# Attention stages paired as slots 1 and 2, then 0 and 3; far queries scaled from the near queries' bank

## The diff under test

The order of the stages changes: blocks of slots (1, 2) and then (0, 3), where it was (1, 0) and then (3, 2). The second FFN takes slots 1 and 2 as its first chunk and slots 0 and 3 as its second. The far queries of three of the four head groups are no longer projected: the near queries' bank is read a second time and multiplied by rel_emb[16]. Projections move to other places among the experts, and the seventh is made inside the last expert's turn and no longer behind it.

```diff
+            if what == FAR:
+                return                                   # attn_pe_project: no matmuls
-            pe.matmul(bank[b], wa_hi[:, w, g, :], t_lo[:, cols], start=False, stop=True).then_inc(a["pr_full"], 1)
-            reader[b] = (a["pr_done"], i + 1)
+            pe.matmul(bank[b], wa_hi[:, w, g, :], t_lo[:, cols], start=False, stop=True).then_inc(a["pr_full"], uses)
+            reader[b] = (a["pr_done"], i + uses)         # uses = 2 for NEAR, else 1
...
+            if PROJ[i][0] == FAR:                        # attn_act_project
+                act.activation(pr_hi[:, i % PBUF, :], bank[proj_bank(i)], ACT.Identity, scale=far_neg[:],
+                               bias=c1[:, K1["qbias"]]).then_inc(a["pr_hi"], 1)
...
+            if what == FAR:                              # attn_dve_project
+                dve.scalar_tensor_tensor(out=QF[:, g, :], in0=src, scalar=rel[:, CLIP:CLIP + 1], in1=hi,
+                                         op0=ALU.mult, op1=ALU.add).then_inc(a["pr_done"], 1)
...
-            PROJ += [(KEY_ODD, g), (FAR, g), (NEAR, g)]
+            PROJ += [(KEY_ODD, g), (NEAR, g), (FAR, g)]
-        BEHIND = range(6, EVEN)
+        BEHIND, LOWERED_BEHIND = range(7, EVEN), range(6, EVEN)
-        PROJ_BANKS = (7, 6, 7, 6, 7, 6, 7, 4, 5, 7, 4, 6, 5)
+        PROJ_BANKS = (7, 6, 6, 7, 6, 6, 7, 4, 4, 7, 4, 6, 5)
...
-        STAGES = [(g, s) for slots in ((1, 0), (3, 2)) for pair in range(GROUPS // 2)
+        STAGES = [(g, s) for slots in ((1, 2), (0, 3)) for pair in range(GROUPS // 2)
                   for g in (2 * pair, 2 * pair + 1) for s in slots]
...
-        CHUNKS = {1: ((0, TPC), (TPC, TPC)), 2: ((0, QS // 2), (QS // 2, QS // 2))}
+        CHUNKS = {1: ((0, TPC), (TPC, TPC)), 2: ((1, QS // 2), (0, QS // 2))}
+        TILE_STEP = {(2, 0): 1, (2, 1): 3}
...
-                        if e >= 5:                       # ffn_pe, before the last expert's down product
-                            attn_pe_project(pe, 2 * (e - 5))
+                        if e in (5, 6):
+                            attn_pe_project(pe, {5: 0, 6: 3}[e])
...
-                    if c and n == 1 and e >= 5:          # behind it
-                        attn_pe_project(pe, 2 * (e - 5) + 1)
+                    if c and n == 1 and e in (5, 7):
+                        for i in {5: (1,), 7: (4, 6)}[e]:
+                            attn_pe_project(pe, i)
...
-            for i in BEHIND:                             # attention_dve
-                if i == BEHIND[-1]:
+            for i in LOWERED_BEHIND:
+                if i == LOWERED_BEHIND[-1]:
                     attn_dve_input(dve, 1)
                 attn_dve_project(dve, i)
```

More of the change, by code:

```diff
@@ L56, in columns @@
     return out, at
-K1, K1_ALL = columns(("ident", P), ("qlo", 1), ("klo", 1), ("klo0", 1), ("qbias", 1),
+K1, K1_ALL = columns(("ident", P), ("qlo", 1), ("klo", 1), ("klo0", 1), ("qbias", 1), ("qneg", 1),
                      ("kbias", 1), ("pad", 1), ("order", EXPERTS), ("head", 4), ("shift", 320), ("neg", P))
@@ L80, in consts @@
     c[:, K1["qbias"]] = 1.0 * (r == 26)[:, None]
+    c[:, K1["qneg"]] = -1.0 * ((r >= HD) & (r < 2 * HD))[:, None]
     klo = 1.0 * ((r == 24) | (r == 25)) - ((r >= 2 * HD) & (r < 3 * HD))
@@ L160, in build @@
         A, A0 = sb("A", [P, BAND]), sb("A0", [P, BAND])
+        far_neg = sb("far_neg", [P, 1])
         sq_far, rel_diff, keep = sb("sq_far", [P, 1]), sb("rel_diff", [P, CLIP]), sb("keep", [P, 1])
@@ L254, in pe_blank, with dve_layer_norm @@
                 pe.matmul(bank[3][:, 0:TILES * PAIR], blank[:, 0:P], blank, start=True, stop=True)
-        def dve_layer_norm(dve, t0, tiles, xn_ready, root_by_pool=False):
-            ts = slice(t0, t0 + tiles)
-            for t in range(t0, t0 + tiles):
+        def dve_layer_norm(dve, t0, tiles, xn_ready, root_by_pool=False, step=1):
+            ts = slice(t0, t0 + step * (tiles - 1) + 1, step)
+            for t in range(t0, t0 + step * tiles, step):
                 ins = dve.bn_stats(bn[:, t, :], X[:, t, :])
             yield from gap(dve, ins)
-            for t in range(t0, t0 + tiles):
+            for t in range(t0, t0 + step * tiles, step):
                 ins = dve.bn_aggr(mv[:, t, :], bn[:, t, :])
@@ L287, in dve_layer_norm, with pool_root @@
                 yield
-        def pool_root(pool, t0, tiles):
-            ts = slice(t0, t0 + tiles)
+        def pool_root(pool, n, c):
+            ts = tiles_of(n, c)
             pool.wait_ge(s_guess, 1)
@@ L303, in pool_root, with pe_transpose_tiles @@
                     pool.wait_ge(s_root_step, step + 1)
-        def pe_transpose_tiles(pe, b, t0, tiles, xn_ready, seen, tr_full):
+        def pe_transpose_tiles(pe, b, t0, tiles, xn_ready, seen, tr_full, step=1):
             wait_bank(pe, b)
@@ L308, in pe_transpose_tiles @@
                 pe.wait_ge(xn_ready, seen + k + 1)
-                ins = pe.matmul(bank[b][:, P * k:P * (k + 1)], xn[:, t0 + k, :], ident, start=(k == 0), stop=True,
+                ins = pe.matmul(bank[b][:, P * k:P * (k + 1)], xn[:, t0 + step * k, :], ident, start=(k == 0), stop=True,
                                 is_transpose=True, skip_group_check=True)
@@ L390, in dve_fold_bias_lo, with step_of @@
                                      op0=ALU.mult, op1=ALU.subtract).then_inc(s_b2, 1)
-        CHUNKS = {1: ((0, TPC), (TPC, TPC)), 2: ((0, QS // 2), (QS // 2, QS // 2))}
+        CHUNKS = {1: ((0, TPC), (TPC, TPC)), 2: ((1, QS // 2), (0, QS // 2))}
+        TILE_STEP = {(2, 0): 1, (2, 1): 3}
         def tiles_of(n, c):
             t0, tiles = CHUNKS[n][c]
-            return slice(t0, t0 + tiles)
+            step = step_of(n, c)
+            return slice(t0, t0 + step * (tiles - 1) + 1, step)
+        def step_of(n, c):
+            return TILE_STEP.get((n, c), 1)
         def tokens_of(n, c):
-            t0, tiles = CHUNKS[n][c]
-            return slice(P * t0, P * (t0 + tiles))
+            return slice(P * (normed(n, c) - CHUNKS[n][c][1]), P * normed(n, c))
         def width_of(n, c):
@@ L447, in pe_ffn_transposes @@
             b = INPUT_BANKS[n, c][0]
-            pe_transpose_tiles(pe, b, t0, tiles, F[n]["xn_ready"], normed(n, c) - tiles, F[n]["tr_full"])
+            pe_transpose_tiles(pe, b, t0, tiles, F[n]["xn_ready"], normed(n, c) - tiles, F[n]["tr_full"], step_of(n, c))
             reader[b] = (F[n]["xnT_ready"], c + 1)
@@ L479, in route_rows @@
                 for k in range(tiles):
-                    ins = pe.matmul(bank[7][0:PAIR, P * k:P * (k + 1)], route_pair[:, t0 + k, :], ident_bf[:],
+                    ins = pe.matmul(bank[7][0:PAIR, P * k:P * (k + 1)], route_pair[:, t0 + step_of(n, c) * k, :], ident_bf[:],
                                     start=(k == 0), stop=True, skip_group_check=True)
@@ L707, in ffn_act @@
                             attn_act_input(act, 0)
-                        if e >= 5:
-                            attn_act_project(act, 2 * (e - 5))
-                            attn_act_project(act, 2 * (e - 5) + 1)
+                        for i in {5: (0, 1, 2), 6: (3,), 7: (4, 5, 6)}.get(e, ()):
+                            attn_act_project(act, i)
             if n == 1:
@@ L806, in add @@
                     dve.wait_ge(f["added"], q)
[L807 to L811, removed]
+                    for k in range(tiles):
+                        t = t0 + step_of(n, c) * k
+                        dve.wait_ge(s_last_tile[k], 1)
+                        dve.scalar_tensor_tensor(out=X[:, t, :], in0=bank[6 + k][:, P * k:P * (k + 1)],
+                                                 scalar=route[:, t, e:e + 1], in1=X[:, t, :],
+                                                 op0=ALU.mult, op1=ALU.add).then_inc(s_last_added[k], 1)
                     return
@@ L816, in add @@
                 for k in range(tiles):
-                    ins = dve.scalar_tensor_tensor(out=X[:, t0 + k, :], in0=bank[4 + e % 2][:, P * k:P * (k + 1)],
-                                                   scalar=route[:, t0 + k, e:e + 1], in1=X[:, t0 + k, :],
+                    t = t0 + step_of(n, c) * k
+                    ins = dve.scalar_tensor_tensor(out=X[:, t, :], in0=bank[4 + e % 2][:, P * k:P * (k + 1)],
+                                                   scalar=route[:, t, e:e + 1], in1=X[:, t, :],
                                                    op0=ALU.mult, op1=ALU.add)
@@ L822, in add_bias @@
             def add_bias(c, e):
-                t0, tiles = CHUNKS[n][c]
-                Xc = X[:, t0:t0 + tiles, :]
+                tiles = CHUNKS[n][c][1]
+                Xc = X[:, tiles_of(n, c), :]
                 dve.wait_ge(f["b2_full"], c + 1)
@@ L874, in ffn_dve @@
                             dve.wait_ge(a["x_added"], LAST_BLOCK + 1)
-                            norm = dve_layer_norm(dve, *CHUNKS[2][1], F[2]["xn_ready"], root_by_pool=True)
```

(50 more changed lines are left out.)

## The program it belongs to

```python
x = x + 0.5 * ffn(layernorm(x))      # top-2 mixture of 8 experts, 128 -> 512 -> 128, then W_out
x = x + attn(layernorm(x))           # 16 heads of 8, causal
x = x + 0.5 * ffn(layernorm(x))
# attn, x is (4, 1024, 128):
a_k = rel_emb[clip(|i - j|, 0, 16)]                  # a factor for each distance
scores = where(causal, -inf, einsum(q, k) * a_k)
ctx = softmax(scores / sqrt(8)) @ v;  out = ctx @ Wo + bo
```

## Baseline

| | |
|---|---|
| runs | 269.8, 270.12, 290.09 us; median 270.12 us |
| profiled execution | 271.87 us; span of its slowest core (core 1) 270.0 us |
| cores | 266.5 to 270.0 us, mean granted clock 0.987 to 1.000 |
| busy, share of the span | PE 94%, DVE 84%, ACT 74%, POOL 31% |
| chain that ended last | PE 77%, DVE 12%, DMA 6%, ACT 3%, issue 2% |

### One profiled run, no edit

How to read it: one execution, slowest core, us unless ns; L and a number is a source line. 1 busy time by engine, 2 the same in 40 slices (tenths; PEclk the granted TensorE clock), 3 DMA queues, 4 the chain that set the end, 5 groups by cost and what they waited for, 6 DMA issues and landing times.

```text
span 270.0 us, 7744 instructions; the slowest of 8 cores (266.5 to 270.0 us)
## 1 busy us (share of the span) xinstructions
PE 253.3 (94%) x3018; PEld 190.3 (70%) x3018; DVE 226.6 (84%) x677; ACT 200.8 (74%) x377; POOL 82.6 (31%) x104
## 2 busy tenths in 40 slices
PE   7789999999999999997899798969999999999995
PEld 4467777776677766854567575747777768989995
DVE  3669999888899999998967879897878847988975
ACT  2499898789999899877486446444666879979981
POOL 7013312000032006627999624333334200500000
PEclk9989999999999999999999999997999999999999
DMA  6895000000000000000000000000000000000000
GB/s 161 197 326 237 2 1 2 0 2 2 1 2 0 4 2 0 4 0 0 2 4 1 2 4 0 2 2 0 4 2 2 2 1 2 2 1 2 22 2 19
DMA packets 2915, 6.94 MB, mean 26 GB/s; under 512 B 320, under 2 KB 1216, under 8 KB 2880
## 3 DMA queue, kind: packets, MB, share of 16 engines
q1 hardware_dynamic: 2880, 6.45, 7.9%
HBM read 6.19 MB, written 0.26 MB: 24 GB/s over the span
## 4 chain that ended last, share of the span: by engine, by line
PE 77%; DVE 12%; DMA 6%; ACT 3%; issue 2%; SPq 1%; DVEq 0%; ACTq 0%
PE PS L565 8%; PE PS L567 7%; PE PS L568 7%; PE PS L527 7%; PE PS L1376 7%; PE PS L528 7%; PE PS L529 7%; DMA stage_km<-w 6%; PE PS L1358 5%; PE PS L1361 4%; PE PS L1322 3%; PE PS L355 2%; PE PS L1325 2%; PE PS L1319 2%; DVE shared L1491 2%; DVE mxp L1483 2%
## 5 line engine op out<-in xcount | busy, mean ns | idle before, releaser
L686 ACT ACTIVATE shared<-PS,par 128x512 f32<-128x512 f32 (+1 forms) x128 | 72.1, 591 | 8.7 <-PE PS L529 7.2
L799 DVE TENSOR_TENSOR mid_lo<-shared,mid_hi 128x512 bf16<-128x512 f32 (+1 forms) x96 | 68.8, 722 | 8.9 <-ACT mid_hi L689 3.3
L1404 ACT ACTIVATE PT<-PS 128x512 f32<-128x512 f32 x80 | 45.1, 596 | 32.5 <-PE PS L1361 19.9
L565 PE MATMUL PS<-weights,mid_hi 128*128 128x128 bf16 x376 | 64.6, 219 | 0.0
L568 PE MATMUL PS<-weights,mid_lo 128*128 128x128 bf16 x376 | 64.5, 219 | 0.0
L567 PE MATMUL PS<-weights,mid_hi 128*128 128x128 bf16 x376 | 64.5, 219 | 0.0
L689 ACT ACTIVATE mid_hi<-PS,par 128x512 bf16<-128x512 f32 x64 | 46.0, 719 | 0.0
L527 PE MATMUL PS<-t_hi,weights 128*128 128x256 bf16 (+1 forms) x124 | 40.8, 329 | 1.0 <-ACT shared L686 0.7
L528 PE MATMUL PS<-t_lo,weights 128*128 128x256 bf16 (+1 forms) x124 | 40.5, 327 | 0.0
L529 PE MATMUL PS<-t_hi,weights 128*128 128x256 bf16 (+1 forms) x124 | 40.4, 326 | 0.0
L565 PEld LDWEIGHTS PS<-weights,mid_hi 128*128 128x128 bf16 x376 | 36.8, 98 | 2.1
(11 more groups left out here) (186 smaller groups left out, 471.4 us busy)
## 6 DMA issues: line engine op xcount, KB each, us to landing
stage_km<-w SPq DMA_DIRECT2D x6, 512.0 KB, 10.6
stage_km<-w SPq DMA_DIRECT2D x4, 256.0 KB, 4.8
par<-p SPq DMA_DIRECT2D x1, 904.5 KB, 10.3
X<-x SPq DMA_DIRECT2D x2, 256.0 KB, 7.2
c<-k SPq DMA_DIRECT2D x1, 224.0 KB, 10.4
par<-p SPq DMA_DIRECT2D x1, 148.0 KB, 4.3
out<-X SPq DMA_DIRECT2D x1, 128.0 KB, 1.7
out<-X SPq DMA_DIRECT2D x2, 64.0 KB, 1.6
```

The costliest lines, as they stand in the source:

```text
L565: pe.matmul(o, m_h, w2_hi[:, e, ht, :], start=(ht == 0 and t == 0), stop=False, skip_group_check=True)
L686: act.activation(units_of(n, c, q, ht, ht + 1)[:, 0, :], bank[ht][:, 0:width], ACT.Relu, bias=b1[:, HT * e + ht:HT * e + ht + 1]).then_inc ...
L799: dve.tensor_tensor(lo, units, hi, ALU.subtract).then_inc(f["lo_dve"], 1)
L1404: act.activation(PT[:, i % RING, :, :], bank[4 + i % 2].rearrange("p (j q) -> p j q", j=4), ACT.Exp).then_inc(a["exp_done"], 1)
```

## On the chip

Change in run time: +0.56%.

The kernel takes 271.16 us where the kernel before takes 269.8 us (medians of 11 runs each), 1.4 us more. The ratio is 1.0056, 95% interval 1.0044 to 1.0067, or about 1.5 us: slower, and within 2%.

The account below looks back on a forecast made before the run. It took TensorE as the bound, VectorE close behind. Far projections 0.5 plus pairing 2.5 minus 0.8 at the end gave some 2.2 us off 270.1: 267.9 us, no change at 2%, range 265.3 to 270.6 us.

Parts of the forecast that it names:

- one projection, 0.64 us, leaves TensorE's path: End of first FFN: six projections before the last expert's down product become five; 0.3 to 0.6 us gained.
- VectorE keeps all its operations: Behind the last down product: the VectorE chain of last adds, layer norm and low rows keeps every operation.
- The forecast for the pairing: Attention: every pair has 10 units for 6 halves, so TensorE waits less; about 2.5 us gained, 0.8 lost at the end.
- a third of 2.9: Attention: a third of TensorE's 2.9 us wait should go, part of the about 2.5 us gained.
- 0.8 us lost at the end: End of attention: last stage has 8 units instead of 6 and less backlog ahead; about 0.8 us worse.
- The waits of 1.1 us and 0.6 us (keys): Attention: these TensorE waits should go, as heads' keys are needed later, behind a stage of four halves instead of two.
- the longer last stage: End of attention: 8 units instead of 6 in the last stage, with less backlog; about 0.8 us lost.
- the stretch that is full of TensorE: 182 to 212 us, TensorE busy throughout: the pairing gains nothing there.
- The forecast's way to slower: Last stage's eight units wait for its maximum, second FFN's later input stalls TensorE: 272 us; slower by over 2%, chance 0.03.

Follow-up runs that it names:

- both edits: Changed kernel plus ten filler matmuls ahead of the second chunk's transposes and the second odd-key projection finished one VectorE operation later; ratio 0.9909 to the kernel before.

## Afterwards

### Why the prediction was wrong

Main cause: in the changed kernel VectorE finishes the second odd-key projection 1.3 us earlier, so GpSimd's spreading of these keys begins while VectorE is in its adds, and the last expert's four subtractions take 5.04 us instead of 3.33. The last add of the first FFN, on VectorE's full track, ends 22.4 us behind the start of the first attention projection instead of 21.1, on every core. With that one operation put back behind the adds the subtractions took 2.48 us and the last add ended after 20.5 us. The ratio to the kernel before, 1.0056 (1.0044 to 1.0067) for the changed kernel, was 0.9942 (0.9912 to 0.9973) with it put back. The two ratios come from different sittings, in which the kernel before itself took 269.7 and 271.2 us; the median core went from 268.3 to 266.4 us.

Where the time went, in means or medians over the cores: +1.3 us up to the last add, +1.0 us behind it, and -0.7 us in attention (-1.6 on four cores); the median core of the profile spans 1.25 us more, and the measured ratio makes 1.5 us.

- The forecast said: one projection, 0.64 us, leaves TensorE's path; VectorE keeps all its operations; a gain of 0.3 to 0.6 us. This is the step that failed: the stretch lost 1.3 us. VectorE's operations up to the last add are indeed the same, but I read their order as if only their number counted. The subtractions have both inputs in SBUF, as do GpSimd's products, and while GpSimd is at work each takes 1.45 us and not 0.60. The trace before had a sign of it: three subtractions of 0.68 us and a fourth, beside GpSimd, of 1.33. The Trainium skill, page "SBUF — State Buffer", section "Who interferes with whom", has a VectorE instruction with two SBUF inputs contend with a GpSimd instruction that reads SBUF, and says that "Issue order, not op shape, decides who blocks". The trace agrees in both directions: GpSimd first, and the four took 5.04 us; VectorE first by 0.15 us, and GpSimd's first product took 3.23 us instead of 1.04. The 0.64 us themselves were priced well: with the operation put back the stretch was 0.65 us shorter than in the kernel before, on every core.

- TensorE's work that is dropped behind the last expert, two projections (1.3 us), was counted as worth nothing, and the layer norm as unmoved. The layer norm came 1.3 us later, and TensorE stood idle for 2.2 us ahead of the second chunk's transposes. Its granted clock then fell to the half level, 1.2 GHz, on all eight cores. The four key projections and the values after them ran at half rate for up to 6.8 us, and the stretch from the last add to the first attention matmul became 10.6 to 12.2 us instead of 10.5. With ten filler matmuls in the gap six cores of eight kept the full clock and needed 10.5 us; with the odd-key operation put back as well all eight did. The Trainium skill, page "TensorE: Matmul & The Clock Gate", section "What's actually happening", has the clock at the half rate by default, and released by activity; the traces agree, since the clock fell after idle time and the filler, whose result nobody reads, held it up on six cores of eight.

- The forecast for the pairing was 2.5 us of waits gained (its parts, 1.1, 0.6 and a third of 2.9, add up to 2.7) and 0.8 us lost at the end. The direction was right, the sum of 1.7 too large: on the kernel before, the pairing alone shortened attention from 90.6 to 89.6 us, 1.0 us, at equal clocks. The waits of 1.1 us and 0.6 us (keys) went as forecast. But TensorE's wait for the wide maxima, of which I had taken a third off, grew from 2.9 to 4.2 us, and 1.5 us of new waits for ScalarE appeared. A wait of 1.7 us for another maximum, which was in the trace before and which I had not listed, shrank to 0.3 us. So the 1.0 us is a balance of misses both ways, and that it has the forecast's sign is in part luck. What the longer last stage costs by itself no run isolated.

- The forecast had the stretch that is full of TensorE gain nothing. Its row, 182 to 212 us before, had a granted clock of 0.94, which I passed over. This was a dip of the clock in the middle of attention, worth 0.9 us, on four cores of eight; it appears on none of the 40 core traces with the new pairing. In the runs a mean clock below 0.998 stands at 112 of 192 core spans of the kernel before and at 12 of 88 with the pairing alone. Why the pairing keeps the clock up there is not shown.

- The forecast's way to slower, 272 us, was that the last stage's eight units or the later input of the second FFN stall TensorE. The outcome was near, the way was not this one: attention got shorter, and from the last Exp to the end both kernels need 50.9 us.

- The sum started from the kernel's median time, 270.1 us, but its rows were those of core 1, whose clock was low in its first 60 us and dipped in attention. It is 2.75 us above the median core (270.0 against 267.25 us), so its waits were right to read, but its span was not the kernel's.

What the dropped far projections are worth by themselves: with both losses repaired the whole change had a median core of 265.7 us, averaged over 4 runs, and the pairing alone, with all far projections still there, 266.0 us over 11. So 1.9 us of TensorE's work bring about 0.3 us. By stretches it is 0.65 us less up to the last add and 0.3 us more in attention.

Open: what decides on which cores the clock falls, since 1.28 us of idle time did it on four of eight, and two cores lost it with the filler in place. Attention takes 89.9 us with the shared bank and 89.6 without; the 0.3 us appear ahead of the last Exps, for which ScalarE waits 1.58 us instead of 1.29, and no run isolated why.

### What to carry to other kernels

Before an operation moves on a full VectorE track, look at what it releases: here the moved operation cost nothing, but it let GpSimd start while VectorE was in instructions that read PSUM, and the SBUF-to-SBUF ones behind them paid 1.7 us for it. Matmuls taken away next to a wait are not free either: look at the granted clock of the stretch that follows, and if it falls, move work into the gap or fill it. Compare medians of all cores before you trust the page of the slowest one, and read the granted clock in a row before you read its busy time.

### What the runs showed of the hardware

- Between VectorE's subtractions and GpSimd's products, all with two inputs in SBUF, the start decided. With GpSimd 0.88 us ahead of the run of four, the two took turns: GpSimd's products took 1.48 us and VectorE's subtractions 1.45. With VectorE 0.15 us ahead the subtractions ran at 0.60 each, back to back, and GpSimd waited for the whole run; where 0.11 us of idle time broke the run before its fourth subtraction, GpSimd got in.
- The same idle time does not move the clock of every core. 2.2 us of it: eight cores of eight; 1.28 us: four of eight; no first gap, but waits of 0.69, 0.29 and 0.27 us in what follows: two of eight with the filler. The kernel before has the waits of 0.69 and 0.29 us, and no core fell; with filler and the operation put back there are 0.69, 0.12 and 0.27 us (core 4), and no core fell either.
- On one or two cores of four of the six profiles (cores 1 and 2 before, core 3 with the filler, core 6 with both edits, core 7 with the pairing alone) the granted clock is 0.97 over the first 60 us. The slowest such core ends 1.8 to 2.8 us behind the median one and sets the kernel's time, which widens the intervals of differences as small as these.
